# Unread matmuls at the end of attention, and loads moved across the edges of the stages

### What does this kernel compute?

```
h = patches(x)  @ decode_weights + decode_biases, channels merged   # 64 images x 196 tokens x 192
Q, K, V = LN(h) @ Wq, LN(h) @ Wk, LN(h) @ Wv                        # 6 heads
s = xpos(Q) @ xpos(K).T * decay_mask ; o = s @ V                    # no softmax
h = h + (groupnorm(o) * silu(LN(h) @ Wg)) @ Wo
routes = argmax(LN(h) @ switch_w + switch_b)                        # capacity per expert: 1960 tokens
h = h + prob_max * (gelu(LN(h)[of expert] @ w1 + b1) @ w2 + b2)     # tokens over capacity pass through
```

### Which lines change?

Tables that were tiles of `attend` become views of `tokenize`'s ring, which now outlives it; the query and key weights with their two tables are loaded from `tokenize`, when the third pair of the last round (94 of 98 in all) is multiplied. One more patch load goes ahead of the wait for the biases. At the end of `attend` the search tables are loaded before the empty rows are marked, the row index is read earlier, and the biases of the first group are loaded after its rows. The blocks end without a drain of GpSimd. TensorE gets 6 + 6 + 8 + 8 + 8 matmuls of a 128x128 table with the cosine table, whose result nothing reads.

```
@@ class AttentionWeights (new)
+        self.wqk, self.cos_t = part(0, 0, 2 * NP, 3, 128), part(0, 18 * NP * 128 // 3, 2, N)
+        self.sin_t, self.wo = part(2, 0, 2, 2, N), part(2, 4 * N, NP, E + D)
...
+    def load_qk(self, sp, a):
+        self.load(sp, a, "Wqk", self.wqk, self.qk_in)
+        self.load(sp, a, "c_cos", self.cos_t, self.qk_in)
+        self.load(sp, a, "c_sin", self.sin_t, self.qk_in)
+
+    def load_others(self, sp, a):
+        self.load(sp, a, "Wv", self.wv[:, :, 0:H * DV], self.others_in)
+        self.load(sp, a, "c_mask", self.mask, self.others_in)
+        self.load(sp, a, "Wg", self.wg, self.others_in)
+        self.load(sp, a, "Wo", self.wo[:, :, E:], self.others_in)
@@ tokenize
-        block = ctx.enter_context(nc.Block())
+        block = ctx.enter_context(nc.Block(no_gpsimd_drain=True))
...
-            load(1, 1)
-            load(2, 2)
-            load(3, 3)
+            for s in range(1, 5):
+                load(s, s)
 
             sp.wait_ge(bias_kept, 16)
             for s in range(RING):
                 load_bias(s, s)
-                if s >= 4:
+                if s >= 5:
                     load(s, s)
...
             for s in range(RING - 2, RING):
                 store_rooted(ROUNDS - 2, s)
+            sp.wait_ge(multiplied, (ROUNDS - 1) * RING + 3)
+            early.load_qk(sp, a)
             for s in range(RING):
                 store_rooted(ROUNDS - 1, s)
@@ attend, SyncE
             load_x(0, 0)
-            for t, name in qk_loads:
-                load_flat(t, name, qk_weights_in)
             load_x(1, 1)
+            early.load_others(sp, a)
             for t, name in loads:
                 load_flat(t, name, weights_in)
...
+            sp.wait_ge(x_in[1], 16 * (PAIRS // 2))
+            first.load_tables(sp, a)
             mark_empty(sp, range(0, E // 2))
 
             sp.wait_ge(pairs_planned, 1)
+            r = first.row_of(sp, groups, 0)
             first.load_weights(sp, a, groups, 0)
-            first.load_tables(sp, a)
             sp.wait_ge(filled, 16 * (E + 1))
             sp.wait_ge(rows_out, 64 * PAIRS)
-            first.load_rows(sp, z_dram, groups, 0)
+            first.load_rows(sp, z_dram, r, 0)
+            first.load_biases(sp, a, groups, 0)
@@ attend, TensorE
+            def keep_clock(n):
+                for _ in range(n):
+                    pe.matmul(s_bank[:, 0, 0:2 * N], block64[:], cos_t.rearrange("p k n -> p (k n)"), start=True, stop=True)
+
             def group_statistics(tail):
...
                           start=False, stop=True).then_inc(stats_summed, 1)
+                if tail == PAIRS - 1:
+                    pe.wait_ge(s_decayed, PAIRS * 6)
+                    keep_clock(6)
+                    pe.wait_ge(scale_ready, PAIRS)
+                    keep_clock(6)
...
                 ins.then_inc(prefix_made, 1)
+                if tail == PAIRS - 2:
+                    keep_clock(8)
+                elif tail == PAIRS - 1:
+                    pe.wait_ge(slots_ready, PAIRS)
+                    keep_clock(8)
+                    pe.wait_ge(pairs_planned, 1)
+                    keep_clock(8)
```

More of the change, by code:

```diff
@@ L38 @@
 PARTS = 3
+PIXELS, WEIGHTS = 2 * C * KC * B, 2 * KC * D
 ROUNDS = HALF // RING
@@ L177, in rsqrt, with __init__, part, load @@
         chain.link(dve.scalar_tensor_tensor(out=y, in0=t, scalar=1.5, in1=y, op0=ALU.add, op1=ALU.mult))
-def tokenize(nc, a, h_dram, bias_dram, xT):
+class AttentionWeights:
+    def __init__(self, ctx, nc, ring):
+        def part(slot, at, *shape):
+            n = math.prod(shape)
+            assert at + n <= (RING - slot) * ring.shape[2]
+            dims = " ".join("abcd"[:len(shape)])
+            flat = ring[:].rearrange("p s x -> p (s x)")[:, slot * ring.shape[2] + at:slot * ring.shape[2] + at + n]
+            return flat.rearrange(f"p ({dims}) -> p {dims}", **dict(zip("abcd", shape)))
+        self.qk_in, self.others_in = (ctx.enter_context(nc.semaphore(name)) for name in ("qk_weights_in", "weights_in"))
+        self.wqk, self.cos_t = part(0, 0, 2 * NP, 3, 128), part(0, 18 * NP * 128 // 3, 2, N)
+        self.sin_t, self.wo = part(2, 0, 2, 2, N), part(2, 4 * N, NP, E + D)
+        self.wv = part(3, 0, 3, H * DV + E)
+        self.mask = part(3, 3 * (H * DV + E), H, WIDE)
+        self.wg = part(3, 3 * (H * DV + E) + H * WIDE, 2, 3, 128)
+        self.block64, self.earlier = part(0, 2696, 128), part(0, 2824, 128)
+        self.expert, self.pick = part(0, 2952, 4, E), part(0, 2984, 4, E)
+        self.gst = part(0, 3016, NP, 2, 6)
+        self.tid = part(2, 1384, NT)
+        self.rank, self.z = part(3, 5880, 4, E), part(3, 5912, 4, E)
+        self.ez, self.swb, self.lst = part(3, 5944, 4, E), part(3, 5976, 4, E), part(3, 6008, 4, 6)
+        self.sw = part(3, 6032, ND, E)[0:DC]
+        self.gate = part(3, 3 * (H * DV + E) + H * WIDE + 768, 2, NP, 2, N)
+    def load(self, sp, a, name, dst, signal):
+        dims = " ".join("abcd"[:len(dst.shape) - 1])
+        sizes = dict(zip("abcd", dst.shape[1:]))
+        sp.dma_start(dst, a[name].rearrange(f"p ({dims}) -> p {dims}", **sizes)).then_inc(signal, 16)
+    def load_qk(self, sp, a):
[7 more added lines that the diff above has]
+        self.load(sp, a, "Wo", self.wo[:, :, E:], self.others_in)
@@ L182, in tokenize @@
+def tokenize(nc, a, h_dram, bias_dram, xT, patches, early):
     with ExitStack() as ctx:
@@ L187, in sem @@
             return ctx.enter_context(nc.semaphore(name))
-        PIXELS, WEIGHTS = 2 * C * KC * B, 2 * KC * D
-        patches = sb("patches", [128, RING, PIXELS + WEIGHTS])
         pix = patches[:, :, 0:PIXELS].rearrange("p s (u c q) -> p s u c q", u=2, c=C)
@@ L577, in __init__, with row_of, load_rows @@
         self.ident_in, self.tables_in = sem("ident_in"), sem("search_tables_in")
-    def load_rows(self, sp, z_dram, groups, g):
+    def row_of(self, sp, groups, g):
+        return sp.value_load(groups[0:1, g:g + 1, 1], min_val=0, max_val=ZROWS - G)
+    def load_rows(self, sp, z_dram, r, g):
         s, n = g % SLOTS, (G if g < WHOLE else 128)
-        r = sp.value_load(groups[0:1, g:g + 1, 1], min_val=0, max_val=ZROWS - G)
         sp.dma_start(self.rows[:, s, 0:n // 128],
@@ L586, in load_weights, with load_biases @@
         s, landed = g % SLOTS, self.weights_in[g % SLOTS]
[L587 to L591, removed]
+        self.e = sp.value_load(groups[0:1, g:g + 1, 0], min_val=0, max_val=E - 1)
+        sp.dma_start(self.w1[:, s], a["w1"][bass.ds(self.e, 1)].rearrange("o p f -> (o p) f")).then_inc(landed, 16)
+        sp.dma_start(self.w2[:, s], a["w2"][bass.ds(self.e, 1)].rearrange("o p m f -> (o p) m f")).then_inc(landed, 16)
+    def load_biases(self, sp, a, groups, g):
+        s, landed = g % SLOTS, self.weights_in[g % SLOTS]
+        sp.dma_start(self.b1[:, s], a["b1"][bass.ds(self.e, 1)].rearrange("o p m -> (o p) m")).then_inc(landed, 16)
+        sp.dma_start(self.b2[:, s], a["b2"][bass.ds(self.e, 1)].rearrange("o p f -> (o p) f")).then_inc(landed, 16)
     def load_tables(self, sp, a):
@@ L596, in load_tables, with attend @@
         sp.dma_start(self.tid[:, 0], a["c_tid"]).then_inc(self.tables_in, 16)
-def attend(nc, a, h_dram, z_dram, xT, prob, count, groups, plan, first):
+def attend(nc, a, h_dram, z_dram, xT, prob, count, groups, plan, first, early):
     with ExitStack() as ctx:
@@ L605, in sem @@
             return ctx.enter_context(nc.semaphore(name))
[L607 to L611, removed]
+        wqk, wv, wg, wo = early.wqk, early.wv, early.wg, early.wo
+        block64, earlier, expert, pick = early.block64, early.earlier, early.expert, early.pick
+        gst, tid, rank, z, ez, swb, lst = early.gst, early.tid, early.rank, early.z, early.ez, early.swb, early.lst
+        sw = early.sw
+        cos_t, sin_t, mask, gate = early.cos_t, early.sin_t, early.mask, early.gate
         gnw = sb("gnw", [128, NP])
         gnb = sb("gnb", [128, NP])
[L614 to L620, removed]
         earlier_b = sb("earlier_b", [128, 128], BF16)
         ones = sb("ones2", [128, 128], BF16)
-        tid = sb("tid", [128, NT])
-        expert, pick = sb("expert", [128, 4, E]), sb("pick", [128, 4, E])
         x = sb("x", [128, 2, 2, 2, N])
@@ L632, in attend @@
         cc = sb("cc", [128, 2, NP, 2, N])
-        gate = sb("gate", [128, 2, NP, 2, N])
-        gst = sb("gst", [128, NP, 2, 6])
         gs = sb("gs", [128, 2, NP, 2])
@@ L640, in attend @@
         row = sb("row", [128, 2, 4, E + ROW])
-        lst = sb("lst", [128, 4, 6])
-        z = sb("logits", [128, 4, E])
         zmax = sb("zmax", [128, 4])
-        ez = sb("ez", [128, 4, E])
-        rank = sb("rank", [128, 4, E])
         route = sb("route", [128, 4])
@@ L660, in attend @@
         QK_SLOT, G_SLOT = (0, 1, 0, 1, 1, 0), (0, 1)
-        qk_weights_in, weights_in = sem("qk_weights_in"), sem("weights_in")
+        qk_weights_in, weights_in = early.qk_in, early.others_in
         ones_made = sem("ones_made")
```

(14 more changed lines are left out.)

### What did one profiled run look like?

The page is one execution under the profiler, slowest core; times in us unless marked ns, Lnnn a source line. Parts: engine busy times, 40 slices in busy tenths (PEclk is TensorE's granted clock), DMA queues, the critical chain, the costliest instruction groups (busy, mean ns, idle before and its releaser), DMA issues.

```text
span 1930.0 us, 35904 instructions
## 1 busy us (share of the span) xinstructions
PE 1798.4 (93%) x12250; PEld 1249.4 (65%) x12250; DVE 1407.0 (73%) x4210; ACT 739.0 (38%) x1800; POOL 1005.0 (52%) x702
## 2 busy tenths in 40 slices
PE   6878779999999999999999999999938999999998
PEld 3444446666666666666666666666627888888887
DVE  6888825777778778778777778777765777576664
ACT  4666613332333333333333333333313443444444
POOL 0000047677777777777776777777731222254442
PEclk9777779999999999999999999999978999999999
DMA  8999740000000000000000000000026565578765
GB/s 342 411 392 392 287 130 22 24 31 28 28 31 28 29 31 28 29 31 29 28 31 28 28 31 28 29 31 28 25 58 231 182 198 180 181 235 249 222 211 183
DMA packets 134836, 228.64 MB, mean 118 GB/s; under 512 B 35472, under 2 KB 103065, under 8 KB 134528
## 3 DMA queue, kind: packets, MB, share of 16 engines
q1 hardware_dynamic: 118704, 204.48, 31.2%
q0 software_dynamic: 14592, 20.88, 3.3%
q10 hardware_dynamic: 1360, 1.00, 0.2%
HBM read 181.11 MB, written 36.59 MB: 113 GB/s over the span
## 4 chain that ended last, share of the span: by engine, by line
PE 72%; DVE 9%; issue 2%; SPq 1%; DMA 1%; POOL 1%; ACT 0%; ACTq 0%; DVEq 0%; POOLq 0%
PE pj L770 19%; PE pj L778 10%; PE ffn_o L1712 10%; PE s_bank L840 8%; PE m_bank L874 7%; PE ffn_h L1695 7%; PE o_bank L854 5%; PE ffn_h L1699 4%; DVE att_rot L1133 3%; DVE prob L1261 2%; DVE att_lst L1231 2%; PE ffn_x L1683 1%; DVE att_row L1234 1%; POOL att_rot L1059 0%; DMA att_sin_t<-in_c_sin 0%
## 5 line engine op out<-in xcount | busy, mean ns | idle before, releaser
L1051 POOL TENSOR_TENSOR att_swapped<-att_swapped,att_sin_t 128x784 f32<-128x784 f32 x192 | 355.0, 1849 | 411.0 <-ACT att_swapped L964 410.2
L1059 POOL TENSOR_TENSOR att_rot<-att_rot,att_swapped 128x784 f32<-128x784 f32 x192 | 355.6, 1853 | 66.0 <-DVE att_rot L1133 60.5
L770 PE MATMUL pj<-att_x,att_wqk 128*128 128x392 f32 x768 | 299.5, 513 | 10.3 <-DMA att_sin_t<-in_c_sin 10.3
L964 ACT ACTIVATE att_swapped<-pj 128x784 f32<-128x784 f32 x192 | 158.0, 823 | 374.9 <-PE pj L778 293.4
L840 PEld LDWEIGHTS s_bank<-att_rot 64*128 64x128 f32 (+1 forms) x3072 | 211.6, 162 | 60.2 <-issue 9.5
L1808 POOL DMA_INDIRECT out<-ffn_y,ffn_token x105 | 106.1, 1010 | 256.2 <-DVE ffn_y L1558 240.0
L1782 ACT ACTIVATE xT<-ffn_h,xT 128x256 f32<-128x256 f32 (+1 forms) x342 | 130.7, 459 | 260.5 <-PE ffn_h L1699 259.4
L1143 DVE TENSOR_TENSOR att_sm<-s_bank,att_mask 128x528 f32<-128x528 f32 x192 | 135.7, 707 | 119.8 <-PE s_bank L840 112.9
L840 PE MATMUL s_bank<-att_rot 64*128 64x196 f32 (+1 forms) x3072 | 211.3, 276 | 5.4 <-POOL att_rot L1059 5.4
L1712 PE MATMUL ffn_o<-xT 128*128 128x192 f32 x1260 | 215.5, 327 | 0.1
L1133 DVE TENSOR_TENSOR att_rot<-pj,att_cos_t 128x784 f32<-128x784 f32 x192 | 186.0, 969 | 39.2 <-ACT att_swapped L964 37.8
(11 more groups left out here) (192 smaller groups left out, 2729.9 us busy)
## 6 DMA issues: line engine op xcount, KB each, us to landing
tok_patches<-in_patches SPq DMA_DIRECT2D x98, 768.0 KB, 7.3
xT<-in_w SPq DMA_DIRECT2D x114, 576.0 KB
att_x<-xT SPq DMA_DIRECT2D x32, 392.0 KB, 2.8
h_rows<-tok_hs SPq DMA_DIRECT2D x98, 96.5 KB, 6.7
xT<-dispatched SPq DMA_DIRECT2D x48, 196.0 KB, 2.5
att_hres<-h_rows SPq DMA_DIRECT2D x32, 193.0 KB
xT<-in_b SPq DMA_DIRECT2D x57, 96.0 KB
ffn_fix_rows<-dispatched SPq DMA_DIRECT2D x24, 196.0 KB, 2.6
```

Source lines behind the costliest of these rows:

```text
L770: ins = pe.matmul(out(side), lhs(side, slice(0, 128), 1 - side, side), rhs(side, slice(0, 128), 1 - side, side), start=first, stop=not first)
L964: act.activation(swapped[:, n % 2].rearrange("p t i n -> p t (i n)"), pj[QK_SLOT[n]][:, ::-1, 0:2 * N], ACT.Copy).then_inc(qk_swapped, 1)
L1051: pool.tensor_tensor(swapped[:, n % 2], swapped[:, n % 2], sin_t[:, n % 2].unsqueeze(2).broadcast_to([128, 2, 2, N]), ALU.mult).then_inc(q ...
L1059: pool.tensor_tensor(dst, dst, swapped[:, n % 2], ALU.add).then_inc(qk_rotated, 1)
```

### What were the times without the change?

| | |
|---|---|
| median of three runs | 1931.37 us (1930.88 to 1931.81) |
| profiled execution: time, span | 1931.93 us, 1930.0 us |
| busy share of the span | PE 93%, DVE 73%, POOL 52%, ACT 38% |
| granted TensorE clock, mean | 0.956 of full |
| PE's share of the chain that ended last | 72% |
| loading a pair of images: issue to landing | 2.8 us |
| SyncE reading the first group's row index, in the chain | 0.27 us |
| a later expert group's first 12 matmuls (L1695), in the chain | 2.65 us |

### What happened to the run time?

Change in run time: -0.46%.

The changed kernel takes 1923.25 us (median of five runs, 1919.89 to 1923.65) against 1931.67 us before in the same rounds. The ratio is 0.9954, 95% interval 0.9943 to 0.9964: faster by 8.4 us.

A forecast was written before the change was run, and what follows sets the result against it. At three of four places TensorE was taken to stand still while something else bounds the time. 5.5 + 1.8 + 0.7 + 0.6 = 8.6 us, so 1922.8 us was predicted, between 1918.0 and 1926.8.

The forecast's parts named there:

- The early weights: Edge of patch and attention stages: TensorE's first product waits only for VectorE's memset of the ones, ending 244.76; saves 5.5 us.
- The unread matmuls: Last pair of images: they stand in the wait for the gate, so the output projection runs at the fast figure; 1.8 us.
- Nothing for the experts' first group: Experts' first group (5.46 us, warm 2.65): no gain, as the last unread matmuls end microseconds before and the clock falls again.
- One more patch ahead: Kernel start: transfers idle about 2 us, room for one more pair of patches; half comes through, 0.7 us.
- The reordered loads ahead of the experts: Ahead of the experts: row index read ahead (0.27 us) and biases moved behind the rows give some 0.6 us.
- The rival: Earlier patches push the whole patch stage into half clock: 98 pairs lose 10.8 us, time 1933.6 us; chance of slower 0.03.

### Why the total was right and three of its four terms were not

The main cause of the measured 8.4 us is two edges. The query and key weights are loaded while the last patches are still being worked on: 5.4 us. And the last block ends without draining GpSimd: 4.4 us. With these two parts alone the kernel took 1921.09 us, against 1932.35 us before. With the drain put back in the last block the changed kernel took 1928.62 us, with the weights loaded late again 1928.11 us.

- **The early weights, predicted at 5.5 us: right.** TensorE's first attention product came 9.18 us after the first image load was issued, and now comes 3.80 us after it. What ends last is VectorE's memset of the ones, as forecast (it ended at 244.99 us, the product began at 245.09 us), and loading the weights late again brought the gap back to 9.15 us.
- **The drain: not in the sum.** The diff drops the drain in three blocks, and the prediction priced none of them. In the profile before, the last scatter's record ends 5.9 us ahead of the span's end, with nothing behind it in the chain. Without the drain it is 1.5 us, with the drain put back 6.0 us.
- **The unread matmuls, predicted at 1.8 us in the last pair: wrong.** The step that failed is that products standing in the wait cost nothing and keep the clock. The output projection did run in 2.19 us instead of 4.12 us. But after 2 us of idling between the two unread sixes the clock fell as the second six began, and these ran for 5.91 us in a wait of 4.3 us, which put the projection off by 1.7 us. Without any unread matmuls the stretch from the scale to the end of the projection was the same 8.16 us. In one of the four profiles with unread products, that of the kernel with the drain put back in the last block, the clock held; the six took 4.22 us and the stretch 6.73 us, 1.4 us less than without unread products. So most of the forecast gain exists where the clock holds; why it held there no run shows. The Trainium skill, "TensorE: Matmul & The Clock Gate", section "Part 1: The HAM clock gate", says of the slow matmuls at a kernel's start that the same kernel shows different numbers of them from run to run. The four profiles here are of kernels alike in this stretch and show such a spread in the middle of the kernel, 5.91 us three times and 4.22 us once.
- **Nothing for the experts' first group: right to within a microsecond.** Its first products ran at half clock in spite of sixteen unread products shortly before; the first layer's first six took 4.46 to 5.46 us with unread products and 5.32 and 5.45 us without, against 5.46 us before.
- **One more patch ahead, predicted at 0.7 us: wrong.** The step that failed is that the idle transfers were free for it. The bias rows that the first product needs are loaded on the same queue behind the patches, and that product started at 16.3 to 16.7 us in all five profiles with five patch loads ahead, at 15.5 us in both with four. In the changed kernel the first load of bias rows was issued 0.4 us later than before (14.46 against 14.08 us), and the product came 2.2 us behind that issue instead of 1.4 us. The patch stage ended no earlier in any of the five. The Trainium skill, "DMA: Bandwidth & Descriptors", section "Queues, rings and completion order", says that each DMA engine takes a queue's descriptors in ring order; the later start, by 0.9 to 1.2 us, agrees.
- **The reordered loads ahead of the experts, predicted at 0.6 us: not found.** The step that failed is that the read is free where it was moved to: ahead of the weights it held them back, and they left 2.99 us after the plan was written instead of 1.56 us. In the changed kernel's profile the rows, issued 2.4 us behind the first of them, took 6.36 us to land instead of 3.06 us. Over all seven profiles the rows took 5.0 to 6.4 us to land where they were issued 2.0 to 2.4 us behind the first weight load, and 3.1 to 3.7 us where it was 2.8 to 5.3 us. The sooner issue did not pay: counted from the final token count, the first kind landed after 16.5 to 18.2 us, the second after 15.7 to 16.2 us. From the final token count to the first group's first layer the changed kernel's profile lost 2.1 us, others with the same order between -0.4 and 0.5 us. With the index read after the weights the kernel took 1922.55 us, which the intervals do not tell from 1923.25 us; whether this order costs anything on average stays open.

So 3.1 us of the predicted 8.6 us did not come from the parts that were to give them, and 4.4 us that were not predicted did. That the total agrees is luck: these nearly cancel, with about 1 us lost between. The rival, a patch stage at half clock throughout, did not happen: that stage ended 0.2 us later, not 10.8 us.

### What carries over to other kernels?

Look at what lies between the last record and the end of the span: 4.4 us of a drain stood there that no busy share and no chain of waits named. Load the next stage's weights while the transfers of the last one run out, and then look for the next waiter, here a memset. Unread matmuls have to fit into the wait at half clock too, or they give back what they gain; and a transfer put into a lull delays what is queued behind it.

### What did the runs show of the hardware that was not expected?

- The end of a block with the drain of GpSimd costs 4.4 us at the end of the kernel (5.9 and 6.0 us against 1.5 us in five profiles without it). At the ends of the other two blocks no such time shows: the first image load was issued at 240.60 and 241.06 us with the drain, at 241.15 to 242.64 us without, and from the final token count to the experts' first layer it took 19.1 and 19.3 us with it, 18.7 to 21.2 us without.
- After the same products and the same 2.0 us of idling TensorE's clock fell in three profiles and held in one. Ahead of the experts it was still full in the window 1447 to 1449 us, although the last unread product ended at 1444.7 us, and half when the products came.
- Reading one number from on-chip memory into SyncE ahead of a load moved that load by about 1.3 us (2.99 us against 1.69 us after the plan; over seven profiles 2.8 to 3.1 us with the read ahead, 1.6 to 1.7 us without).
